# The masking fill of a softmax divided between VectorE and GpSimd, in attention on eight cores

**Profiler page.** How to read it: one execution, slowest core, us unless ns; L and a number is a source line. 1 busy time by engine, 2 the same in 40 slices (tenths; PEclk the granted TensorE clock), 3 DMA queues, 4 the chain that set the end, 5 groups by cost and what they waited for, 6 DMA issues and landing times. The chain is left out here.

```text
span 448.8 us, 7957 instructions; the slowest of 8 cores (445.9 to 448.8 us)
## 1 busy us (share of the span) xinstructions
PE 388.8 (87%) x3124; PEld 194.2 (43%) x3124; DVE 366.4 (82%) x535; ACT 280.1 (62%) x441; POOL 105.3 (23%) x83
## 2 busy tenths in 40 slices
PE   4799979887998999999999999995787898898773
PEld 1244554633544545454454555562474432243222
DVE  0015787579999999999999999739957889999984
ACT  1002120247887888878887878725845597999943
POOL 4003300120000001001010101000000368999960
PEclk9998999996999999999999999999999999999996
DMA  8976700050000000000000000000005000000001
GB/s 230 318 133 168 266 10 1 0 189 0 1 2 0 3 0 2 2 2 1 1 1 1 1 2 1 1 1 0 1 4 187 1 0 1 0 2 0 0 1 23
DMA packets 12052, 17.55 MB, mean 39 GB/s; under 512 B 7024, under 2 KB 8560, under 8 KB 11888
## 3 DMA queue, kind: packets, MB, share of 16 engines
q1 hardware_dynamic: 12016, 17.05, 12.9%
HBM read 16.78 MB, written 0.26 MB: 38 GB/s over the span
## 5 line engine op out<-in xcount | busy, mean ns | idle before, releaser
L746 ACT ACTIVATE l_probs<-l_probs,l_neg_max 128x1024 f32<-128x1024 f32 x72 | 83.0, 1153 | 21.4 <-DVE l_neg_max L851 21.4
L839 DVE TENSOR_TENSOR l_scaled_scores<-wide,adj_rows 128x1024 f32<-128x1024 f32 x72 | 87.6, 1217 | 4.9 <-PE wide L519 4.4
L756 ACT ACTIVATE l_probs_t<-pair 128x512 f32<-128x512 f32 x140 | 75.7, 593 | 22.7 <-PE pair L533 22.6
L851 DVE CUSTOM_DVE_ANT_0 l_probs<-l_scaled_scores,l_probs 128x1024 f32<-128x1024 f32 x72 | 87.4, 1213 | 0.1
L519 PE MATMUL wide<-l_keys,l_xt 64*128 64x512 f32 x256 | 70.9, 631 | 0.3 <-DVE l_scaled_scores L839 0.3
L533 PEld LDWEIGHTS pair<-ident,l_probs 64*128 64x128 f32 x1136 | 42.1, 141 | 58.2 <-issue 49.0
L533 PE MATMUL pair<-ident,l_probs 64*128 64x64 f32 x1136 | 51.3, 231 | 18.0 <-ACT l_probs_t L756 12.3
L549 PE MATMUL spare<-l_probs_t,xn 128*64 128x256 f32 x480 | 58.6, 386 | 0.0
L846 DVE TENSOR_SCALAR l_probs<-l_scaled_scores 128x1024 f32<-128x1024 f32 x72 | 49.1, 682 | 0.1
L549 PEld LDWEIGHTS spare<-l_probs_t,xn 128*64 128x64 f32 x480 | 31.7, 136 | 30.2 <-issue 8.3
L1419 DVE SCALAR_TENSOR_TENSOR adj_rows<-wide,l_agg_f,l_beta 128x1024 f32<-128x1024 f32 x32 | 40.8, 1276 | 1.4 <-ACT l_c_and_cbeta L1314 0.7
(11 more groups left out here) (337 smaller groups left out, 551.2 us busy)
## 6 DMA issues: line engine op xcount, KB each, us to landing
adjT<-in_adjT SPq DMA_DIRECT2D x8, 512.0 KB, 13.2
adj_rows<-in_adj SPq DMA_DIRECT2D x8, 512.0 KB, 11.9
adjT_early<-in_adjT SPq DMA_DIRECT2D x1, 2048.0 KB, 9.6
l_adjT_late<-in_adjT SPq DMA_DIRECT2D x1, 2048.0 KB, 9.4
l_w_raw<-in_weight SPq DMA_DIRECT2D x1, 1536.0 KB, 15.7
l_whT<-in_WhT SPq DMA_DIRECT2D x2, 256.0 KB, 17.2
l_wh<-in_Wh SPq DMA_DIRECT2D x2, 256.0 KB, 6.3
xn<-in_x SPq DMA_DIRECT2D x1, 256.0 KB, 3.6
```

Source lines behind the costliest of these rows:

```text
L746: nc.scalar.activation(a.probs[q % RING][:, :], a.probs[q % RING][:, :], ACT.Exp, bias=a.neg_max[:, col:col + 1], scale=-1.0, accum_out=a. ...
L756: nc.scalar.activation(a.probs_t[n % 2][:, :, turned_columns(c, t)], half_of(k.pair, t).rearrange("p (m n) -> p m n", n=F), ACT.Copy).then ...
L839: nc.vector.tensor_tensor(by_parity(a.scaled_scores[q % 2][:, :]), by_parity(k.wide[q % 2][:, :]), adj_by_parity(q % NC), ALU.mult).then_i ...
L851: nc.vector.tensor_tensor_reduce(out=a.probs[q % RING][:, :], in0=a.scaled_scores[q % 2][:, :], in1=a.probs[q % RING][:, :], scale=-1.0, s ...
```

**Starting point.**

| what | value |
|---|---|
| median of 3 runs (lowest, highest) | 447.77 us (447.16 to 448.25) |
| the profiled execution: its time / span of its slowest core | 450.5 us / 448.8 us |
| busy in the span: TensorE, VectorE, ScalarE, GpSimd | 87%, 82%, 62%, 23% |
| the scale pass L839, 72 times | 87.6 us, 1217 ns each |
| the third pass L851, 72 times | 87.4 us, 1213 ns each |
| the fill pass L846, 72 times | 49.1 us, 682 ns each |
| VectorE idle before L839, waiting for the scores | 4.4 us |
| the heads' steps, from the first scale pass to the last | about 93 to 285 us |
| the output layer's steps | about 301 to 324 us |

**Reference program.**

```python
def gat_layer(x, graph, W, b):
    h = x @ W
    s = jnp.einsum('bnd,bmd->bnm', h, h) * graph      # 1024 x 1024 scores
    s = jnp.where(s == 0.0, NEG_INF, s)               # NEG_INF = -1e16
    a = jax.nn.softmax(s, axis=2)
    return jnp.einsum('bnm,bmd->bnd', a, h) + b
heads = jax.vmap(lambda W, b: gat_layer(flow_x, graph, W, b))(Wh, bh)   # 8 heads
x = jax.nn.leaky_relu(cat, negative_slope=0.01)       # cat: the heads side by side
out = gat_layer(x, graph, W_out, b_out)
return jax.nn.leaky_relu(out, negative_slope=0.01)
```

**Modification.** In the steps of `shared_fills` VectorE fills columns 0 to 767 and GpSimd columns 768 to 1023. These are all steps of the output layer but the last, and in the heads all but the last step and but steps 3, 4 and 5 of each head: 39 and 7 steps. GpSimd starts its part when VectorE's part is done (`filled`), and the third pass of that step waits for it (`rest_filled`). GpSimd's other jobs keep their places, now in one loop over the steps.

```diff
+    FIRST_FILL = 3 * N // 4
+    shared_fills = [q for q in range(ST - 1) if out or q % NC not in (3, 4, 5)]
...
-                nc.vector.tensor_scalar(a.probs[q % RING][:, :], a.scaled_scores[q % 2][:, :], 0.0, MASKED, ALU.is_equal, ALU.mult).then_inc(filled, 1)
+                own = slice(0, FIRST_FILL if q in shared_fills else N)
+                nc.vector.tensor_scalar(a.probs[q % RING][:, own], a.scaled_scores[q % 2][:, own], 0.0, MASKED, ALU.is_equal, ALU.mult).then_inc(filled, 1)
                 if q + 1 < ST:
                     scaled_scores(q + 1)
                 dve.wait_ge(filled, q + 1)
+                if q in shared_fills:
+                    dve.wait_ge(rest_filled, shared_fills.index(q) + 1)
...
+            def fill_rest(q):
+
+                own = slice(FIRST_FILL, N)
+                pool.wait_ge(filled, q + 1)
+                nc.gpsimd.tensor_scalar(a.probs[q % RING][:, own], a.scaled_scores[q % 2][:, own], 0.0, MASKED, ALU.is_equal, ALU.mult).then_inc(rest_filled, 1)
+
+            if out:
+                for q in shared_fills:
+                    fill_rest(q)
+            else:
...
+                for q in range(ST):
+                    if q in shared_fills:
+                        fill_rest(q)
+                    if q >= NC + 3 and q % NC == 3:
+                        spread_inverse((q - NC) // NC)
+                    if q >= 2 * NC + 4 and q % NC in (4, 5):
+                        add_mix((q - 2 * NC) // NC, q % NC - 4)
```

More of the change, by code:

```diff
@@ L490, in attention_pass @@
     last_mixed, mask_step, rinv_spread, late_read, last_sums, last_inv, rows_read = (sem(n) for n in ("last_mixed", "mask_step", "rinv_spread", "late_read", "last_sums", "last_inv", "rows_read"))
-    h2_summed, h2_folded = sem("h2_summed"), sem("h2_folded")
+    h2_summed, h2_folded, rest_filled = sem("h2_summed"), sem("h2_folded"), sem("rest_filled")
+    FIRST_FILL = 3 * N // 4
+    shared_fills = [q for q in range(ST - 1) if out or q % NC not in (3, 4, 5)]
     sums_at = [k.wide[0][:, H2 + p * 2 * P:H2 + (p + 1) * 2 * P] for p in range(2)]
@@ L959, in _ @@
         def _(pool):
-            if not out:
+            def fill_rest(q):
[6 more added lines that the diff above has]
+            else:
                 w = k.hyper
@@ L978, in spread_inverse @@
                     pool.wait_ge(rinv_ready, i + 1)
-                    pool.wait_ge(filled, min(NC * i + 12, ST))
+                    pool.wait_ge(filled, NC * i + 12)
                     if i >= 1:
@@ L982, in spread_inverse, with add_mix @@
                     nc.gpsimd.tensor_copy(a.rinv_of[:, :, :], a.rinv[:, :].unsqueeze(2).broadcast_to([P, NC, F])).then_inc(rinv_spread, 1)
[L984 to L987, removed]
+                def add_mix(i, p):
+                    own = columns_of(p)
                     pool.wait_ge(slot_read, slot_of["mix", i] + 1)
[L989 to L996, removed]
+                    pool.wait_ge(filled, NC * i + 21 + p)
+                    if i == 0:
+                        nc.gpsimd.tensor_copy(a.h2t[:, own], a.mix_part[:, own]).then_inc(mixed, 1)
+                    else:
+                        pool.wait_ge(mixed, 2 * i - 1 + p)
+                        nc.gpsimd.tensor_tensor(a.h2t[:, own], a.h2t[:, own], a.mix_part[:, own], ALU.add).then_inc(mixed, 1)
+                for q in range(ST):
[5 more added lines that the diff above has]
+                        add_mix((q - 2 * NC) // NC, q % NC - 4)
                 for p in range(2):
```

**Predicted.** TensorE was taken to pace the middle heads, VectorE the first head, the last's end and the output layer. Savings of 0.9 us (output layer) and 0.7, 0.2 and 0.3 us (heads) made 2.1 us: 445.7 us, between 444.2 and 448.9.

**After the run.** The edit cost 0.66% of the run time.

The changed kernel takes 451.27 us (449.57 to 452.27, 7 runs) against 448.28 us (447.16 to 448.81, 7 runs) for the kernel before, run beside it: ratio 1.0066, 95% interval 1.0051 to 1.0082. It is 3.0 us slower. In the experiments further down, one run of the kernel with the smaller share (466.33 us) and one of the kernel with the earlier start (462.20 us) went slower at a lower clock on some cores: the medians count them, the ratios and the differences leave them out.

The account below looks back on a forecast made before the run.

Parts of the forecast that it names:

- The step that failed: GpSimd's fill of 256 columns in the shared steps: 0.4 to 0.9 us, from halved 512-column rows with some fixed cost.
- That just fits: GpSimd's 0.4 to 0.9 us pass was to end within about 0.9 us, before the third pass could start.
- The slot: Time for GpSimd before the third pass: about 0.9 us, starting 0.08 us after VectorE's fill ends.
- The saving of a fill: VectorE's 46 shortened fills: 0.60 to about 0.47 us each, 0.13 us a step, 6.1 us in all as ceiling.
- Which stages would feel it: Gains in the output layer (0.9 us), first, second and last heads' steps; middle heads' 0.65 us each becomes waits for TensorE.
- The heads' term: Heads: about 0.7 us from the first head's five or six shared steps, 0.2 from the second, 0.3 from the last steps.
- That VectorE does not set the 24.48 us: Middle heads: TensorE sets the pace; VectorE is busy 23.88 us of 24.48 and idles 0.6 us waiting for scores.
- the 0.77 us in which TensorE idles: TensorE's missing 0.77 us in a whole head is the head projection's exchange with ScalarE, which no faster fill shortens.
- That the scale pass is not disturbed: VectorE's scale pass beside GpSimd's work: GpSimd's add did not lengthen it (1.22 us).
- The strongest way to slower: GpSimd's comparison with multiply at 1.4 us: third pass waits 0.5 us in 46 steps, near 462 us; slower by over 0.2%: 0.16.

Follow-up runs that it names:

- the kernel with the smaller share: The changed kernel with the split at column 896, so VectorE fills 896 columns and GpSimd 128: 447.21 us, ratio 0.9964 to the kernel before.
- the kernel with the earlier start: The changed kernel with GpSimd's fill started once scaled scores are there and the buffer is free: 448.61 us, ratio 0.9999 to the kernel before.

**Why the prediction was wrong.**

**The main cause.** The prediction said 445.7 us, faster by 2.1 us; it became 3.0 us slower. GpSimd's comparison and multiplication over 256 columns takes 1.07 us, and only about 0.83 us are free between VectorE's fill and its next third pass. VectorE waits for GpSimd in 40 of the 46 shared steps. The wait is 6.7 us in all, and in each of these steps VectorE also loses the 0.08 us by which the scale pass and the third pass used to overlap: from start to start the 40 third passes come 9.9 us later. The shorter fills give back 6.1 us of it, and in the heads VectorE waits about 2 us less for scores, as it comes later by itself. What is left makes up most of the 2.6 us that the two stages lost. With GpSimd's arithmetic replaced by a light one (0.40 us) and everything else kept, the kernel took 445.32 us against 448.60 us before.

**The step that failed** is the duration of GpSimd's pass, "0.4 to 0.9 us", with "That just fits". Two rows stood behind it: a multiplication with an addition over 512 columns at 618 ns, and a comparison alone over 512 columns at 1521 ns. The change does a comparison and a multiplication. Halving the comparison's row with 0.2 us fixed gives about 0.86 us; that was taken as the upper end, when the multiplication still had to be added. Measured: the comparison alone 0.85 us, both 1.07 us. So the comparison's row was a lower bound. The other row would not have priced the multiplication either: over 256 columns a multiplication with an addition took 0.40 us, no longer than a plain copy, while the multiplication behind the comparison added 0.22 us.

**The slot** between VectorE's fill and its third pass was sized at 0.9 us. The way there was right (0.08 us from the end of VectorE's fill to GpSimd's start), the way back was left out. From the start of a shortened fill to the third pass are 0.47 + 1.14 = 1.61 us; the fill takes 0.56 us of it and the way there 0.08 us, which leaves 0.97 us; the third pass started 0.14 us after GpSimd's end, so 0.83 us are free. Set against the step of before, a pass of up to about 0.96 us would have broken even (0.83 plus the 0.13 us saved); 1.07 us was 0.11 us beyond it, and that is the 0.12 us by which a shared step grew, 2.88 to 3.00 us.

**The saving of a fill**, 0.13 us a step and 6.1 us in all, was right: 49.1 to 43.0 us, 0.60 to 0.47 us from start to start.

**Which stages would feel it** was right, though with the other sign. The seven shared steps of the output layer lost 0.87 us, the stretch from the first scale pass of the heads through 11 fills 1.07 us, the next eight steps 0.31 us, the four middle heads nothing (24.41 to 24.49 us each for 24.47 to 24.48). The forecast of what a quick GpSimd would bring can be checked on the kernel with the light arithmetic: output layer 0.92 us (forecast 0.9), heads 1.55 us (forecast 1.2), middle heads 24.48 us as before, with VectorE's wait for the scores grown from 0.5 to 1.2 us. The heads' term was too small because it counted five or six shared steps ahead of the point from which TensorE sets the pace; there are eight, and they saved 1.07 us where 0.7 was forecast. That VectorE does not set the 24.48 us is borne out by this. That the 0.77 us in which TensorE idles there is all its exchange with ScalarE in the head projection is not shown: the trace of before gives ScalarE as what ended 0.38 us of it and nothing for the other 0.39 us, and no run changed the exchange.

**That the scale pass is not disturbed** was right: 1217 ns in both kernels. Nor did it slow GpSimd: with 128 columns for GpSimd the pass took 0.64 us both beside a scale pass and where VectorE was idle. It was luck of the place: with GpSimd's fill started earlier, beside the third pass, GpSimd took 1.98 us and VectorE's fill 0.74 us, and the kernel came out level with before (448.61 and 448.60 us). The Trainium skill, page "SBUF — State Buffer", section "Who interferes with whom", says that a VectorE instruction with two SBUF inputs contends with a GpSimd instruction that reads SBUF, and that one with at most one SBUF input outside the two-port modes does not. The trace agrees on both: the third pass has two inputs in SBUF (GpSimd's 1.07 us became 1.98 us, of which 0.99 us lay beside it), the scale pass has one in SBUF and one in PSUM (1.07 to 1.09 us at all 46 places).

**The strongest way to slower** was named, a slow comparison with a multiply, but at 1.4 us and 462 us with a small chance, and the range's upper end of 448.9 us left out the case in between, which is the one that came. Between "fits" and "14 us slower" lay all durations from 0.83 to 1.4 us. An upper bound as long as the slot itself (0.9 us for 0.9 us by the prediction's own figures) should have given a range reaching past 451 us.

**What to carry to other kernels.**

A part handed to another engine has to fit a slot with both signals in it: here 0.08 us there and 0.14 us back. Measure the slot from start to start of VectorE's passes; the 0.08 us by which they overlap, and which a wait takes away, is then counted. Work out the break-even duration (slot plus what is saved) before choosing the share; with 256 columns the division lost 3.0 us, with 128 columns it won 1.6 us. Price a GpSimd pass by a row with the same operations: one that lacks an operation is only a lower bound (a comparison 0.85 us, with a multiplication behind it 1.07 us), and a comparison is not priced by a multiplication. And where two engines are both 97% busy, as TensorE and VectorE are in a middle head, the gain of relieving one is counted only in the stages in which the other has room.

**What the runs showed of the hardware.**

A comparison on GpSimd is dear: 256 columns of fp32 took 0.40 us with a multiplication and an addition (as long as GpSimd's copies of 256 columns in the kernel before), 0.85 us with a comparison alone and 1.07 us with a comparison and a multiplication, the last at 3.3 ns a column. On VectorE the same comparison and multiplication cost 0.5 ns a column: 256 columns less saved 0.13 us.

The Trainium skill, page "GPSIMD Engine Reference", section "7. Performance pitfalls for Q7 kernels", gives 2.03 cycles an element for bodies with a comparison, and 1.03 when two are unrolled. At that page's clock of 1.2 GHz this would be an estimate of 1.7 ns a column at most, 0.43 us for 256; the runs show about twice that a column (3.3 ns), and 1.07 us in all, for the pass with the comparison and multiplication, and the measurement decides.

With GpSimd's fill started before VectorE's, its pass took 1.98 us, 0.91 us more than its 1.07 us. It started 0.99 us before VectorE's third pass made way for the next row (307.56 to 308.55) and ended 0.99 us after. That fits a GpSimd that does next to nothing until the third pass is over and then runs; it was not taken apart further.

VectorE's fill gets in its way too, and either of the two can be the one that pays. Behind a third pass VectorE's fill took 0.19 us longer from start to start, and GpSimd's remaining 0.99 us were not lengthened. In the first step of the heads and of the output layer, where no third pass lies ahead and the two fills start within 0.12 us of each other, VectorE's fill kept its 0.56 us and GpSimd's pass took 1.38 and 1.44 us instead of 1.07 us. Neither stood still for the whole of the other's pass. What decides which of them waits is left open.
